# A recommendation tower's feature products by pairs of samples in two halves of TensorE's array

**Profiler page.** How to read it: one execution, slowest core, us unless ns; L and a number is a source line. 1 busy time by engine, 2 the same in 40 slices (tenths; PEclk the granted TensorE clock), 3 DMA queues, 4 the chain that set the end, 5 groups by cost and what they waited for, 6 DMA issues and landing times.

```text
span 115.0 us, 1698 instructions
## 1 busy us (share of the span) xinstructions
PE 105.2 (92%) x621; PEld 89.4 (78%) x621; DVE 66.2 (58%) x111; ACT 41.8 (36%) x79; POOL 58.3 (51%) x68
## 2 busy tenths in 40 slices
PE   1496399999999999999999999999999999999993
PEld 0183277888888888888886999999999888678870
DVE  2581999989999999999774244244244211101100
ACT  4535165094192392550152433543633201120111
POOL 4777777777777777777776776750000000000000
PEclk9999958999999999999999999999999999999999
DMA  2988989888599681249811121434243242000000
GB/s 69 277 313 329 382 290 328 285 292 311 99 312 365 156 306 46 57 143 364 260 53 46 54 60 55 148 94 121 70 98 100 63 120 71 4 6 0 0 0 0
DMA packets 10481, 17.66 MB, mean 154 GB/s; under 512 B 4672, under 2 KB 6338, under 8 KB 10472
## 3 DMA queue, kind: packets, MB, share of 16 engines
q1 hardware_dynamic: 8532, 13.82, 36.4%
q0 software_dynamic: 1792, 3.67, 11.2%
q10 hardware_dynamic: 148, 0.06, 0.2%
HBM read 16.05 MB, written 1.50 MB: 153 GB/s over the span
## 4 chain that ended last, share of the span: by engine, by line
PE 84%; DMA 6%; SPq 3%; DVE 3%; ACT 1%; issue 1%
PE ps L449 21%; PE ps L516 19%; PE ps L520 19%; PE ps L476 9%; DMA space<-in_oh_ids 6%; PE ps L430 5%; PE ps L489 5%; PE ps L474 3%; DVE table_lo L286 2%; DVE one_hot L313 1%; SPq L211 1%; SPq L208 1%; PE ps L496 1%; ACT h L388 1%; PE ps L498 1%
## 5 line engine op out<-in xcount | busy, mean ns | idle before, releaser
L266 POOL DMA_INDIRECT rows<-in_tbl,idx x56 | 57.0, 1017 | 17.5 <-issue 16.8
L516 PE MATMUL ps<-one_hot,table_hi 128*128 128x512 f32 x102 | 42.4, 415 | 4.4 <-DVE one_hot L313 4.3
L520 PE MATMUL ps<-one_hot,table_lo 128*128 128x512 f32 x102 | 41.7, 409 | 0.2 <-DVE table_lo L286 0.2
L313 DVE TENSOR_SCALAR one_hot<-space,row_no 128x1024 fp32r<-128x1024 int32 (+1 forms) x60 | 38.8, 679 | 4.2 <-PE ps L520 2.4
L516 PEld LDWEIGHTS ps<-one_hot,table_hi 128*128 128x128 f32 x102 | 20.2, 198 | 9.8 <-DVE one_hot L313 3.9
L449 PE MATMUL ps<-e_t 128*108 128x108 f32 x256 | 25.5, 259 | 0.3 <-issue 0.3
L449 PEld LDWEIGHTS ps<-e_t 128*108 128x108 f32 x256 | 24.9, 175 | 0.6 <-issue 0.5
L520 PEld LDWEIGHTS ps<-one_hot,table_lo 128*128 128x128 f32 x102 | 20.2, 198 | 4.9 <-DVE table_lo L286 0.7
L355 ACT CAST table_hi<-space 128x512 fp32r<-128x512 f32 (+1 forms) x24 | 14.2, 645 | 23.6 <-PE ps L520 16.0
L324 DVE COPY space<-ps 108x432 f32<-108x432 f32 x16 | 9.7, 608 | 18.8 <-PE ps L449 18.8
L286 DVE TENSOR_TENSOR table_lo<-space,table_hi 128x512 fp32r<-128x512 f32 (+1 forms) x24 | 17.0, 713 | 2.3 <-DMA space<-in_oh_ids 2.3
(11 more groups left out here) (28 smaller groups left out, 20.8 us busy)
## 6 DMA issues: line engine op xcount, KB each, us to landing
space<-in_tbl SPq DMA_DIRECT2D x8, 448.0 KB, 5.1
space<-in_oh_ids SPq DMA_DIRECT2D x5, 512.0 KB, 7.1
space<-in_tbl SPq DMA_DIRECT2D x3, 576.0 KB, 4.3
fold<-space SPq DMA_DIRECT2D x16, 91.1 KB
rows<-in_tbl,idx POOLq DMA_INDIRECT x56, 3.7
space<-in_tbl SPq DMA_DIRECT2D x12, 64.0 KB, 4.8
w<-in_w SPq DMA_DIRECT2D x1, 702.0 KB
z<-fold SPq DMA_DIRECT2D x4, 156.0 KB
```

Of the source, the lines that this page charges most:

```text
L266: nc.gpsimd.indirect_dma_start(out=rows[:, t, n, :], out_offset=None, in_=tables[f], in_offset=bass.IndirectOffsetOnAxis(ap=idx[:, t, f:f ...
L313: nc.vector.tensor_scalar(one_hot[:, n % OH_RING, 0:n_ids], ids_all[:, k % IDS_RING, 0:n_ids], row_no[:, by, c:c + 1], None, ALU.is_equal) ...
L516: nc.tensor.matmul(bank[:, 2 * (k % 2) + i, :], table_hi[:, k % 2, i, rows_c], picked, start=c == 0, stop=False)
L520: last = nc.tensor.matmul(bank[:, 2 * (k % 2) + i, :], table_lo[:, k % 2, i, rows_c], picked, start=False, stop=c == CHUNKS[k] - 1)
```

**Timings so far.**

| | us |
|---|---|
| device time, median of 3 (lowest to highest) | 116.66 (116.23 to 116.73) |
| device time of the profiled execution | 116.77 |
| its span | 115.0 |
| PE busy | 105.2 (92%) |
| DVE busy | 66.2 (58%) |
| POOL busy | 58.3 (51%) |
| ACT busy | 41.8 (36%) |
| mean granted TensorE clock | 0.985 |

**Computes.**

```python
vecs = [dense] + [tbl_f[ids[:, f]] for f in range(26)]        # 27 vectors (512, 128)
E = stack(vecs, axis=1)                                       # (512, 27, 128)
prod = einsum("bfd,bgd->bfg", E, E)[:, upper triangle]        # (512, 351)
x = concat([dense, prod, dense], axis=1)                      # (512, 607)
h1 = relu(x @ W_top1 + b_top1)                                # (512, 512)
h2 = relu(h1 @ W_top2 + b_top2)                               # (512, 256)
out = h2 @ W_top3                                             # (512, 1)
```

**Modification.** The products take two samples per matmul (54 x 54 results). Even pairs go to partitions 0 to 53 of a PSUM bank and odd pairs to 64 to 117, so neighbouring matmuls use different 64-column halves of the array. A bank now holds eight groups of four samples, and a tile fills four banks instead of eight, from a ring of three instead of four. `gs` keeps all four tiles, so nothing waits for an old fold. The top layers run in three stages, of tiles 0, 1 and 2, and 3. The first stage and all transposes of tile 3 are placed between the products of tile 2 and those of tile 3.

```diff
+PAIR = 2
+HALF = 64
+PER_BANK = 8
-NBANK = GS // S
+NBANK = GS // PER_BANK
-TOP = [(0, 2), (2, 4)]
+TOP = [(0, 1), (1, 3), (3, 4)]
-AFTER_BANK = {(0, 2): (2, 3), (1, 2): (3, 0), (1, 6): (3, 1), (2, 4): (3, 2), (2, 6): (3, 3)}
+AFTER_BANK = {(0, 0): (2, 3)}
...
-        gs = space[:, 0:2 * S * F * GS].rearrange("p (r s g b) -> p r s g b", r=2, s=S, g=F)
+        gs = space[:, 0:NT * PAIR * F * GS].rearrange("p (t s g b) -> p t s g b", t=NT, s=PAIR, g=F)
-        e_t = sb("e_t", [D, BATCH // S, F, S])
+        e_t = sb("e_t", [D, BATCH // PAIR, F, PAIR])
-        GRAM_BANKS = 4
+        GRAM_BANKS = 3
+        LATE = NQ * (NT - 1)
...
         def group_bank(n):
-            return bank[:, 4 + n % 4, :].rearrange("p (f b) -> p f b", b=P)
+            at = 4 + n % 4 if n < LATE else 3 + n % 2
+            return bank[:, at, :].rearrange("p (f b) -> p f b", b=P)
...
-                                 gs[s:S * F:S, t % 2, s, :, :].rearrange("p g b -> p (g b)")).then_inc(fold_out[t], 16)
+                                 gs[first:first + PAIR * F - 1:PAIR, t, s % PAIR, :, :].rearrange("p g b -> p (g b)")
+                                 ).then_inc(fold_out[t], 16)
...
-                    if t >= 2 and j == 0:
-                        act.wait_ge(fold_out[t - 2], 16 * S)
                     nc.scalar.copy(
-                        gs[0:S * F, t % 2, :, :, S * j:S * (j + 1)],
-                        gram_bank(i).rearrange("p (b g s) -> p s g b", s=S, g=F)).then_inc(gs_act, 1)
+                        gs[0:HALF + PAIR * F, t, :, :, PER_BANK * j:PER_BANK * (j + 1)],
+                        gram_bank(i).rearrange("p (b g s) -> p s g b", s=PAIR, g=F)).then_inc(gs_act, 1)
...
-                    for g in range(S):
-                        both = e_t[:, t * GS + S * j + g, :, :].rearrange("p f s -> p (f s)")
-                        last = nc.tensor.matmul(gram_bank(i)[:, g * S * F:(g + 1) * S * F], both, both,
-                                                start=True, stop=True)
+                    for g in range(PER_BANK):
+                        for h in range(S // PAIR):
+                            pair = (t * GS + PER_BANK * j + g) * (S // PAIR) + h
+                            both = e_t[:, pair, :, :].rearrange("p f s -> p (f s)")
+                            to = bank[HALF * h:HALF * h + PAIR * F, i % GRAM_BANKS, g * PAIR * F:(g + 1) * PAIR * F]
+                            last = nc.tensor.matmul(to, both, both, start=True, stop=True)
...
-            for t in range(NT):
+            for t in range(NT - 1):
                 products(t)
+            transpose_group(3, 0)
+            transpose_group(3, 1)
             top_layers(0)
+            transpose_group(3, 2)
+            transpose_group(3, 3)
+            products(NT - 1)
             top_layers(1)
+            top_layers(2)
```

More of the change, by code:

```diff
@@ L173, in group_bank @@
         def group_bank(n):
-            return bank[:, 4 + n % 4, :].rearrange("p (f b) -> p f b", b=P)
+            at = 4 + n % 4 if n < LATE else 3 + n % 2
+            return bank[:, at, :].rearrange("p (f b) -> p f b", b=P)
         def group_places(t, q):
             f = G0 + 4 * q
-            return e_t[:, t * GS:(t + 1) * GS, f:f + len(GROUPS[q]), :].rearrange("p g f s -> p f g s")
+            pairs = slice(t * P // PAIR, (t + 1) * P // PAIR)
+            return e_t[:, pairs, f:f + len(GROUPS[q]), :].rearrange("p g f s -> p f g s")
         def gram_bank(i):
-            return bank[0:S * F, i % GRAM_BANKS, 0:S * S * F]
+            return bank[0:HALF + PAIR * F, i % GRAM_BANKS, 0:PER_BANK * PAIR * F]
         def top_bank(b, i):
@@ L232, in _ @@
                 for s in range(S):
+                    first = HALF * (s // PAIR) + s % PAIR
                     sp.dma_start(fold[t, s, :].rearrange("(f n) -> f n", f=F),
-                                 gs[s:S * F:S, t % 2, s, :, :].rearrange("p g b -> p (g b)")).then_inc(fold_out[t], 16)
+                                 gs[first:first + PAIR * F - 1:PAIR, t, s % PAIR, :, :].rearrange("p g b -> p (g b)")
+                                 ).then_inc(fold_out[t], 16)
                 sp.wait_ge(fold_out[t], 16 * S)
@@ L321, in keep_products @@
                     dve.wait_ge(gram_done, i + 1)
-                    if t >= 2 and j == 1:
-                        dve.wait_ge(fold_out[t - 2], 16 * S)
                     nc.vector.tensor_copy(
-                        gs[0:S * F, t % 2, :, :, S * j:S * (j + 1)],
-                        gram_bank(i).rearrange("p (b g s) -> p s g b", s=S, g=F)).then_inc(gs_dve, 1)
+                        gs[0:HALF + PAIR * F, t, :, :, PER_BANK * j:PER_BANK * (j + 1)],
+                        gram_bank(i).rearrange("p (b g s) -> p s g b", s=PAIR, g=F)).then_inc(gs_dve, 1)
             def top_layers(b):
@@ L342, in _ @@
             top_layers(0)
+            keep_products(NT - 1)
             top_layers(1)
+            top_layers(2)
         @block.scalar
@@ L361, in keep_unit @@
                     nc.scalar.copy(e_t[:, :, 1 + TABLE0[k] + i, :],
-                                   bank[:, 2 * (k % 2) + i, :].rearrange("p (g s) -> p g s", s=S)).then_inc(table_kept, 1)
+                                   bank[:, 2 * (k % 2) + i, :].rearrange("p (g s) -> p g s", s=PAIR)
+                                   ).then_inc(table_kept, 1)
             def keep_group(t, q):
@@ L367, in keep_group @@
                 nc.scalar.copy(group_places(t, q), group_bank(n)[:, 0:len(GROUPS[q]), :]
-                               .rearrange("p f (g s) -> p f g s", s=S)).then_inc(kept, 1)
+                               .rearrange("p f (g s) -> p f g s", s=PAIR)).then_inc(kept, 1)
             def keep_products(t):
@@ L396, in keep_dense @@
                 act.wait_ge(dense_in, 16)
-                nc.scalar.copy(e_t[:, :, 0, :].rearrange("p (t g) s -> p t g s", t=NT),
-                               dense[:, :].rearrange("p (t s g) -> p t g s", t=NT, s=S)).then_inc(dense_kept, 1)
+                for j in range(S // PAIR):
+                    nc.scalar.copy(e_t[:, j::S // PAIR, 0, :].rearrange("p (t g) s -> p t g s", t=NT),
+                                   dense[:, :].rearrange("p (t j s g) -> p t j g s", t=NT, j=S // PAIR, s=PAIR)[:, :, j]
+                                   ).then_inc(dense_kept, 1)
             act.dma_start(idx[:], idx_dram).then_inc(idx_in, 16)
@@ L416, in _ @@
             act.wait_ge(w_in, 16 * 5)
-            for t in range(NT):
+            for t in range(NT - 1):
                 keep_products(t)
+            keep_group(3, 0)
+            keep_group(3, 1)
             top_layers(0)
+            keep_group(3, 2)
+            keep_group(3, 3)
+            keep_products(NT - 1)
             top_layers(1)
+            top_layers(2)
         @block.tensor
@@ L426, in transpose_group @@
                 pe.wait_ge(rows_in[t][q], 16 * len(GROUPS[q]))
-                if n >= 4:
+                if n >= LATE + 2:
+                    pe.wait_ge(kept, n - 1)
+                elif n >= 4:
                     pe.wait_ge(kept, n - 3)
@@ L434, in products @@
                 if t == 0:
-                    pe.wait_ge(dense_kept, 1)
+                    pe.wait_ge(dense_kept, S // PAIR)
                     pe.wait_ge(table_kept, len(ONE_HOT))
```

**Forecast.** TensorE limited the kernel before; after, SyncE's folds were to hold the middle stage until 89.7, ending at 101.3. Last stage to 108.2, tail 1.9 (span 110.1), device time 1.7 (111.8), clock 0.7: 112.5 us, range 110.5 to 117.2.

**Outcome.** Run time went down by 4.4%.

| | before | after |
|---|---|---|
| device time, median (lowest to highest) | 116.68 us (116.23 to 116.73) | 112.78 us (111.26 to 114.52) |
| ratio after to before | | 0.956 (0.952 to 0.959) |
| device time of the profiled execution | 116.77 us | 111.26 us |
| its span | 115.0 us | 109.4 us |
| PE busy | 105.2 us | 96.3 us |

The kernel is faster by 4.4% (4.1 to 4.8), about 5.2 us. Two of the four executions after, 113.9 and 114.52 us, showed a lower granted clock (0.97, the other two 0.984 and 1.00) and are left out of the ratio, though not of the median; no trace shows where they lost it.

A forecast was written before the change was run, and what follows sets the result against it.

The forecast's parts named there:

- Does the array work on two halves at once?: In the products, the two array halves work side by side, taken as likelier than taking turns; products then cost about 12 us.
- Products of 24.3 us become about 12.: On TensorE, 256 product instructions at about 95 ns, 24.3 us, become 512 with 54 columns each, about 12 us in all.
- The 26.4 us that the prediction split up: TensorE's time from 63.15 us to the first top stage at 89.57, taken as products with their 20 late transposes.
- Most of it does not arrive, since SyncE's chain of folds sets the middle stage.: SyncE's folds start at 67.4 and end the third z at 87.7; after 2 us landing, the middle stage runs 89.7 to 101.3.
- Idle TensorE of about 3 us before the first and the middle stage, 0.7 us for a falling clock.: TensorE idles about 3 us before each of these top stages; a falling clock costs up to 1.8 us each, 0.7 added.
- The last stage in 6.9 us, the tail in 1.9.: Last top stage: 3.5 us first layer, 1.7 second, 1.7 evictions and last row, to 108.2; then about 1.9 us tail.
- The way to the other side, 117.2 us if the halves take turns.: Halves take turns, TensorE stays full to 89.57: span 115.5, device time 117.2 us or more; slower was given 0.19.
- Its 5.5 us for the first stage: In the case of halves taking turns, the first of the terms 5.5 + 11.6 + 6.9 + 1.9 us added after 89.57.

**Why the prediction was nearly right, point by point.**

The main cause of the gain is that neighbouring product matmuls run in different halves of the array at the same time: 26.6 ns for an instruction against 51.0 ns when all use one half. With the halves, but the top layers in two stages as before, the kernel took 112.07 us (ratio 0.961); with the new order alone 118.33 us (1.016); with both, the change, the ratio is 0.956. With the halves used in blocks of eight matmuls instead of in turn it took 116.1 us, and with all products in one half 119.83 us.

- **Does the array work on two halves at once?** The prediction took this as likelier, and said that no row showed it: an open bet that came good. It does: 26.6 ns per 54-column instruction in turn, 42.7 in blocks of eight matmuls, 51.0 in one half. The Trainium skill, TensorEngine Tiling (Array Packing), Key Properties, says that different tiles of the array can load weights and multiply in parallel. The runs agree, for neighbours in the instruction stream: 1.9 times the rate.
- **Products of 24.3 us become about 12.** The 26.4 us that the prediction split up hold 16 transposes and not 20 (four of the 20 end before the first product), so the products had taken 24.7 us. They became 13.8: 10.38 up to 73.97 us without the transposes between them and a stall of 0.15, and 3.41 for the last tile. The term was 1.8 us too small: two halves went at 1.9 times the rate of one, and 54 columns in one half cost 51.0 ns, more than half of the 96 for 108. Little of this shows in the time, as the longer products only used up time in which TensorE would have waited for z. By this trace the margin was what TensorE still waited for the third tile's z, 1.27 us; products longer than that again would have lengthened the kernel.
- **Most of it does not arrive, since SyncE's chain of folds sets the middle stage.** The mechanism was right and its times close: the chain started at 67.72 (forecast 67.4), the third z was issued by 87.86 (87.7), and the middle stage ran from 89.31 to 101.16 (89.7 to 101.3). But the chain is one limit beside a second just under it. With the waits for z taken away, by reading other data of the same size, the kernel took 108.83 us (ratio 0.931), only 2.9 us less by the ratios and 2.0 between the profiled executions, and TensorE then had no wait of about 1 us left ahead of a stage or of the last tile's products but the one for ScalarE. Products, stages and waits of TensorE had already filled all but 1.27 us of the time up to the middle stage.
- **Idle TensorE of about 3 us before the first and the middle stage, 0.7 us for a falling clock.** This step failed. The idle times were 1.4 (from the end of eight transposes near 74.85 to 76.29) and 1.3 us (88.04 to 89.31), since the products were slower than forecast and a third wait was not foreseen: 1.1 us before the last tile's products, for two copies of transposed rows on ScalarE. The copies themselves take 0.89 us; the first stage's output copy (0.26 us) and the issue of its store (0.50 us), which stand ahead of them, add about 0.3 us by an estimate, as they run mostly while TensorE still transposes. The granted clock stayed at 1.00 from 62.5 us to the end of the profiled execution, so the 0.7 us weren't due there: 111.8 by the sum without it, 111.26 measured. The worry was sound all the same: with two stages in the old order the clock did fall, to 0.71 over the last tile's products, which took 4.66 us instead of 3.41.
- **The last stage in 6.9 us, the tail in 1.9.** Measured 6.49 (101.16 to 107.65) and 1.75.
- **The way to the other side, 117.2 us if the halves take turns.** The halves don't take turns, but the kernel with all products in one half shows what that would cost. The sign was right, the price too low: it takes 119.83 us. An instruction of 54 columns then costs 51.0 ns, over half of 96, which the prediction named and did not price, and the wait of 1.0 us for ScalarE's copies, which it did not foresee, is paid too. Its 5.5 us for the first stage came from no row; that stage took 6.56 us in the kernel after.

Where the 10.9 us that the products gave up (24.7 to 13.8) went, by the traces of the two profiled executions: 1.4 us into three stages instead of two (6.56 + 11.85 + 6.49 = 24.9 against 11.64 + 11.84 = 23.5), 1.4 into the wait for the first z, 1.1 into the wait for ScalarE's copies, 1.3 into the wait for the third z, 0.15 into a stall in the middle of the products that is put down to "issue". That leaves 10.9 - 5.35 = 5.5, and the stretch from the first product to the last matmul shrank from 49.9 to 44.6 us, by 5.3.

**What to carry to other kernels.**

If a matmul computes blocks of which only the diagonal is used, smaller matmuls in different column halves of the array can cost half, as here, if neighbours in the instruction stream alternate between the halves: the loop order alone decided between 111.5 and 116.1 us. When an engine that was full becomes twice as fast, list what was hidden behind it (a gather, a DMA chain, a copy out of PSUM that the next matmul needs) before adding up the saving; here half of it was given back. A new order that fills waits costs time as long as there are no waits (+1.6%), and once there are its worth was too small to show here (0.961 to 0.956, intervals overlapping).

**What the runs showed of the hardware.**

- A 54-column fp32 matmul instruction with its weight load costs 26.6 ns when neighbours alternate between column halves, 42.7 ns in blocks of sixteen instructions per half, and 51.0 ns in one half with every second pair written over the one before. The 108-column one costs 96 ns. The difference between 42.7 and 51.0 is open.
- It is the multiplications that overlap, and not the weight loads alone, as far as rates can tell. In the top stages (rows below) six instructions with 128 columns take 0.67 us, 112 ns each, and six with 256 take 1.30 us, 217 ns each, with weights of the same size: twice the columns take 1.94 times as long, so little of it is the load. At that rate an estimate for 54 columns is 46 to 47 ns, and 26.6 is well under it. No run separates the two directly.

```profile
76.78 0.67 PE ps L495 x6
...
89.98 1.30 PE ps L495 x6
```

- With waits of 1.44, 1.19 and 0.47 us for gathers and copies, PE busy 2.30 of 5.40 us, the granted clock then was 0.71 on average over 4.6 us (between its two levels, 1.2 and 2.4 GHz), and 128 product instructions took 4.66 us instead of 3.41. With waits of 1.4 and 1.1 us spread over 9.5 us, PE busy 7.09 of them, it stayed at 1.00.
- Evictions did not become the limit although the products took half the time: a bank of 32 instructions fills in 0.85 us, its eviction takes 0.52 us on ScalarE or 0.61 us on VectorE, in turn. The page TensorEngine Tiling (Array Packing) of the Trainium skill warns, under PSUM Bottleneck, that evacuation may become the bottleneck after a fourfold speedup of TensorE and advises both engines for it. The speedup here is 1.9, and with both engines this trace has no stall where a bank would be waited for: its one stall inside the products, 0.15 us at 71.28, comes after 299 of their instructions (32 and 267), in the middle of a bank of 32.
